# Moving the last weight of a graph network from its own node stage into the feed-forward stage

**Profiler page.** How to read it: one execution, slowest core, us unless ns; L and a number is a source line. 1 busy time by engine, 2 the same in 40 slices (tenths; PEclk the granted TensorE clock), 3 DMA queues, 4 the chain that set the end, 5 groups by cost and what they waited for, 6 DMA issues and landing times. The chain is left out here.

```text
span 5475.4 us, 68540 instructions
## 1 busy us (share of the span) xinstructions
PE 2975.7 (54%) x13524; PEld 2004.0 (37%) x13524; DVE 2763.1 (50%) x11327; ACT 2618.0 (48%) x6522; POOL 3734.3 (68%) x3336
## 2 busy tenths in 40 slices
PE   1222121000544545699996888888699993222266
PEld 1112121000333333344443444444466662222255
DVE  3443443997333333488886333333499992100056
ACT  3555554896111111477775433333377771111178
POOL 4777776787777777588887777777423226777712
PEclk8555555555766766899998999999899996555579
DMA  7434344664333333344443444444333333333388
GB/s 266 90 84 90 85 89 78 208 223 157 61 58 61 59 60 59 85 145 147 147 147 116 96 97 93 97 93 96 80 132 131 130 116 65 60 62 59 51 262 306
DMA packets 391420, 621.75 MB, mean 114 GB/s; under 512 B 91064, under 2 KB 194684, under 8 KB 389696
## 3 DMA queue, kind: packets, MB, share of 16 engines
q0 software_dynamic: 196000, 273.43, 23.7%
q1 hardware_dynamic: 188040, 313.91, 18.2%
q10 hardware_dynamic: 7320, 33.78, 1.6%
HBM read 361.02 MB, written 259.84 MB: 113 GB/s over the span
## 5 line engine op out<-in xcount | busy, mean ns | idle before, releaser
L262 POOL DMA_INDIRECT agg<-msg_out,msg_target x392 | 630.9, 1609 | 160.9 <-issue 113.3
L238 PE MATMUL att_sums<-att_val,att_same 128*128 128x130 f32 x784 | 185.0, 429 | 749.9 <-ACT att_val L432 396.5
L238 PE MATMUL msg_p_sum<-msg_msg,msg_same 128*128 128x128 f32 x1568 | 285.8, 356 | 458.9 <-DVE msg_msg L758 458.8
L282 POOL DMA_INDIRECT msg_x_src<-x,msg_idx x392 | 394.9, 1007 | 152.1 <-issue 117.9
L282 POOL DMA_INDIRECT msg_x_dst<-x,msg_idx x392 | 383.9, 979 | 119.5 <-issue 119.5
L238 PEld LDWEIGHTS msg_p_sum<-msg_msg,msg_same 128*128 128x128 f32 x1568 | 262.8, 262 | 538.0 <-DVE msg_msg L758 278.4
L238 PEld LDWEIGHTS att_sums<-att_val,att_same 128*128 128x128 f32 x784 | 172.2, 332 | 762.4 <-issue 762.4
L238 PE MATMUL conv_sums<-conv_val,conv_same 128*128 128x128 f32 x784 | 181.7, 425 | 467.0 <-ACT conv_val L1484 233.0
L881 PE MATMUL msg_p_src<-ident,msg_u 128*128 128x128 f32 x392 | 119.2, 330 | 489.5 <-DVE msg_u L780 489.5
L262 POOL DMA_INDIRECT agg<-conv_out,conv_target x196 | 314.5, 1605 | 89.2 <-issue 66.6
L262 POOL DMA_INDIRECT agg<-att_out,att_target x196 | 316.2, 1613 | 77.1 <-issue 58.3
(11 more groups left out here) (181 smaller groups left out, 10420.6 us busy)
## 6 DMA issues: line engine op xcount, KB each, us to landing
agg<-zero SPq DMA_DIRECT2D x98, 512.0 KB, 4.4
x<-gru_x POOLq DMA_DIRECT2D x98, 264.0 KB, 2.4
ff_x<-x SPq DMA_DIRECT2D x98, 264.0 KB, 2.8
x<-ff_x POOLq DMA_DIRECT2D x98, 262.0 KB, 2.5
nconv_x<-x SPq DMA_DIRECT2D x98, 262.0 KB, 4.9
natt_agg<-agg SPq DMA_DIRECT2D x98, 260.0 KB, 2.8
x<-natt_x POOLq DMA_DIRECT2D x98, 260.0 KB, 2.8
gru_x<-x SPq DMA_DIRECT2D x98, 260.0 KB, 3.4
```

Of the source, the lines that this page charges most:

```text
L238: product = nc.tensor.matmul(sums[:, j, 0:columns], K.same[:, s, i, (j - first) * P:(j - first + 1) * P], rows[:, s, i, :], start=(i == fi ...
L262: pool.indirect_dma_start(table[:, :], bass.IndirectOffsetOnAxis(ap=K.target[:, s, j:j + 1], axis=0), out[:, s, j, :], None, compute_op=AL ...
L282: pool.indirect_dma_start(rows[:, s, j, :], None, source[:, :], bass.IndirectOffsetOnAxis(ap=K.idx[:, s, at + j:at + j + 1], axis=0)).then ...
```

**Old kernel.**

| what | value |
| --- | --- |
| median of 3 runs | 5467.95 us (5465.2 to 5472.89) |
| the profiled execution, its time / its span | 5477.05 us / 5475.4 us |
| busy share of the span: PE, DVE, ACT, POOL | 54%, 50%, 48%, 68% |
| DRAM read, written | 361.02 MB, 259.84 MB |
| conv's indirect adds, 196 | 314.5 us on POOL, mean 1605 ns |
| node attention, 1000 to 1250 us: store of isq_all, L621 on DVE, 71 times | 11.3 us, mean 159 ns |

**Computes.**

```python
h = jnp.maximum(_layernorm(x, axis=-1), 0.0)
# _L3_gnn_ref(h, edge_index, W):
deg = segment_sum(ones, row, num_segments=n_nodes)
inv_sqrt = rsqrt(deg + 1.0)
xs = h * inv_sqrt[:, None]
agg = segment_sum(xs[col], row, num_segments=n_nodes) + xs
out = agg * inv_sqrt[:, None]
x = x + jnp.matmul(out, W.T)
```

**Patch.** ff gives each group, once its new rows x3 and their norm are known, three more steps: Relu of the normed rows, scaled by the inverse root of the degree (`own`); a transpose; the product with the last weight (`xw`). It stores `xw` for the edges, and stores `x3 + isq * xw` as the result's first summand straight into the output. conv gathers rows of `xw`, sums equal keys with no Relu, scales the sums by the inverse root of the degree of the edge's target and adds them into the output. nconv and its table, and the clearing of that table in the second message stage, are gone. x1 has one column more, from which the first message stage keeps the factor for each edge (`isq_src`).

```diff
@@ nodes_attention, offset_of_x1
+                nc.vector.tensor_scalar(x1[:, s, :, D + 2], isq_all[:, bass.ds(T * g, T)], 0.0, None, ALU.add)
@@ edges_message
-                if clears is not None:
-                    sp.dma_start(block_of(clears, g), c["zero"][:, 0:clears.shape[2]]).then_inc(cleared, 16)
...
+                if not two:
+                    last = nc.vector.tensor_scalar(isq_src[:, bass.ds(T * g, T)], x_src[:, s, :, D + 2], 0.0, None,
+                                                   ALU.add)
@@ nodes_feedforward, vector
+            def results(g, k, s):
+                dve.wait_ge(xw_ready, g + 1)
+                if past(g, RING):
+                    dve.wait_ge(res_out[s], 16 * k)
+                for j in range(T):
+                    last = nc.vector.scalar_tensor_tensor(res[:, s, j, :], xw[:, s, j, :], isq[:, s, j:j + 1],
+                                                          x3[:, s, j, :], ALU.mult, ALU.add)
+                last.then_inc(res_ready, 1)
...
                 leak(g, s)
+                if past(g, 6):
+                    results(g - 6, *before(k, s, 6))
@@ nodes_feedforward, scalar
+            def own_rows(g, s):
+                act.wait_ge(off3_ready, g + 1)
+                if past(g, 2):
+                    act.wait_ge(own_flipped, g - 1)
+                for j in range(T):
+                    last = nc.scalar.activation(own[:, s % 2, j, :], x3[:, s, j, :], ACT.Relu,
+                                                scale=scale3[:, s % 2, j:j + 1], bias=off3[:, s % 2, j:j + 1])
+                last.then_inc(own_ready, 1)
+
+            def own_flip_out(g, s):
+                act.wait_ge(own_flipped, g + 1)
+                if past(g, 2):
+                    act.wait_ge(w_made, g - 1)
+                nc.scalar.activation(own_t[:, s % 2, :], p_own[:, :], ACT.Copy).then_inc(own_t_ready, 1)
+
+            def products(g, k, s):
+                act.wait_ge(w_made, g + 1)
...
+                nc.scalar.activation(xw[:, s, :, :], p_w[:, :, :], ACT.Copy).then_inc(xw_ready, 1)
+
             def step(g, k, s):
                 hidden(g, s)
                 if ahead(g, groups, 1):
                     flip_out(g + 1, (s + 1) % RING)
+                if past(g, 4):
+                    own_flip_out(g - 4, (s - 4) % RING)
                 if ahead(g, groups, 2):
                     root(g + 2, (s + 2) % RING)
                     normalise(g + 2, (s + 2) % RING)
                 if past(g, 2):
                     root3(g - 2, (s - 2) % RING)
+                if past(g, 3):
+                    own_rows(g - 3, (s - 3) % RING)
+                if past(g, 5):
+                    products(g - 5, *before(k, s, 5))
@@ nodes_feedforward, tensor
                 if ahead(g, groups, 1):
                     flip(g + 1, (s + 1) % RING)
+                if past(g, 4):
+                    own_flip(g - 4, (s - 4) % RING)
+                if past(g, 5):
+                    weigh(g - 5, (s - 5) % RING)
                 if past(g, 1):
                     outputs(g - 1, (s - 1) % RING)
@@ edges_convolution
+            def sums_out(g, s):
+                dve.wait_ge(summed, g + 1)
+                if past(g, 2):
+                    dve.wait_ge(added, 16 * T * (g - 1))
+                nc.vector.tensor_tensor(out[:, s, :, :], sums[s][:, :, :],
+                                        isq_src[:, bass.ds(T * g, T)].unsqueeze(2).to_broadcast([P, T, D]),
+                                        ALU.mult).then_inc(out_ready, 1)
...
-                pe.wait_ge(val_ready, g + 1)
+                pe.wait_ge(dst_in[s], 16 * T * (k + 1))
...
-                sum_equal_keys(nc, K, s, sums[s], D, val).then_inc(summed, 1)
+                sum_equal_keys(nc, K, s, sums[s], D, x_dst).then_inc(summed, 1)
@@ build
-        edges_convolution(nc, c, x3, a["idx"], a["src_row"], agg[2], EG, targets_src)
-        nodes_convolution(nc, c, groups_of(x3, n_nodes), groups_of(agg[2], n_nodes), groups_of(a["out"], n_nodes), NG)
+        edges_convolution(nc, c, xw, a["idx"], a["src_row"], a["out"], EG, targets_src, isq_src)
```

More of the change, by code:

```diff
@@ L22 @@
 A0 = D + 2
-X1 = D + 2
+X1 = D + 3
 X2 = D + 4
-X3 = D + 3
 LN_EPS = 1e-5
@@ L677, in nodes_attention, with edges_message @@
     sc.close()
-def edges_message(nc, c, x, idx_d, row_d, attr_d, table, groups, targets_all, layer, clears):
+def edges_message(nc, c, x, idx_d, row_d, attr_d, table, groups, targets_all, layer, isq_src):
     two = layer == 2
@@ L715, in edges_message @@
     attr_in, src_in, dst_in = sc.sem2("attr_in"), sc.sem2("src_in"), sc.sem2("dst_in")
-    u_ready, cleared = sc.sem("u_ready"), sc.sem("cleared")
+    u_ready = sc.sem("u_ready")
     flipped, src_t_ready, dst_t_ready = sc.sem("flipped"), sc.sem("src_t_ready"), sc.sem("dst_t_ready")
@@ L733, in step @@
                 index_loads(sp, K, g, k, s, idx_d, row_d)
-                if clears is not None:
-                    sp.dma_start(block_of(clears, g), c["zero"][:, 0:clears.shape[2]]).then_inc(cleared, 16)
             sweep(sp, groups, step)
-            if clears is not None:
-                sp.wait_ge(cleared, 16 * groups)
         @block.gpsimd
@@ L1191, in nodes_gated, with nodes_feedforward @@
     sc.close()
-def nodes_feedforward(nc, c, x2_v, y_v, x3_v, groups, isq_all):
+def nodes_feedforward(nc, c, x2_v, y_v, xw_v, out_v, groups, isq_all):
     sc = Scope(nc, "ff")
@@ L1212, in nodes_feedforward @@
     rest = sc.sb("rest", [P, RING, T, D])
-    x3 = sc.sb("x3", [P, RING, T, X3])
+    x3 = sc.sb("x3", [P, RING, T, D])
+    isq = sc.sb("isq", [P, RING, T])
+    scale3 = sc.sb("scale3", [P, 2, T])
+    off3 = sc.sb("off3", [P, 2, T])
+    own = sc.sb("own", [P, 2, T, D])
+    own_t = sc.sb("own_t", [P, 2, W])
+    xw = sc.sb("xw", [P, RING, T, D])
+    res = sc.sb("res", [P, RING, T, D])
+    p_own = sc.ps("p_own", [P, W])
+    p_w = sc.ps("p_w", [P, T, D])
     p_t = sc.ps("p_t", [P, W])
@@ L1216, in nodes_feedforward @@
     p_o = [sc.ps(f"p_o{s}", [P, T, D]) for s in range(2)]
-    x_in, y_in, x3_out = sc.sem2("x_in", RING), sc.sem2("y_in", RING), sc.sem2("x3_out", RING)
+    x_in, y_in = sc.sem2("x_in", RING), sc.sem2("y_in", RING)
+    xw_out, res_out = sc.sem2("xw_out", RING), sc.sem2("res_out", RING)
+    off3_ready, own_ready, own_flipped = sc.sem("off3_ready"), sc.sem("own_ready"), sc.sem("own_flipped")
+    own_t_ready, w_made = sc.sem("own_t_ready"), sc.sem("w_made")
+    xw_ready, res_ready = sc.sem("xw_ready"), sc.sem("res_ready")
     std_ready, std3_ready, stats_ready = sc.sem("std_ready"), sc.sem("std3_ready"), sc.sem("stats_ready")
@@ L1223, in nodes_feedforward @@
     hid_made, pre_ready, hid_ready = sc.sem("hid_made"), sc.sem("pre_ready"), sc.sem("hid_ready")
-    biased_ready, rest_ready, out_made, x3_ready = (sc.sem("biased_ready"), sc.sem("rest_ready"),
-                                                    sc.sem("out_made"), sc.sem("x3_ready"))
+    biased_ready, rest_ready, out_made = sc.sem("biased_ready"), sc.sem("rest_ready"), sc.sem("out_made")
     with nc.Block() as block:
@@ L1241, in store @@
             def store(g, s):
-                pool.wait_ge(x3_ready, g + 1)
-                pool.dma_start(block_of(x3_v, g), x3[:, s, :, :].rearrange("p t d -> p (t d)")).then_inc(x3_out[s], 16)
+                pool.wait_ge(res_ready, g + 1)
+                pool.sem_inc(sc.ticks, 1)
+                pool.dma_start(block_of(out_v, g), res[:, s, :, :].rearrange("p t d -> p (t d)")
+                               ).then_inc(res_out[s], 16)
+                pool.wait_ge(xw_ready, g + 1)
+                pool.sem_inc(sc.ticks, 1)
+                pool.dma_start(block_of(xw_v, g), xw[:, s, :, :].rearrange("p t d -> p (t d)")).then_inc(xw_out[s], 16)
             def bias(g, k, s):
@@ L1254, in step @@
                     bias(g + 2, *after(k, s, 2))
-                if past(g, 3):
-                    store(g - 3, (s - 3) % RING)
+                if past(g, 6):
+                    store(g - 6, (s - 6) % RING)
             bias(0, 0, 0)
@@ L1259, in _ @@
             sweep(pool, groups, step, RING, 2)
-            for g in (groups - 3, groups - 2, groups - 1):
+            for g in range(groups - 6, groups):
                 store(g, g % RING)
             for s in range(RING):
-                pool.wait_ge(x3_out[s], 16 * rounds_of(groups, s))
+                pool.wait_ge(xw_out[s], 16 * rounds_of(groups, s))
+                pool.wait_ge(res_out[s], 16 * rounds_of(groups, s))
         @block.vector
@@ L1270, in finish @@
                 if past(g, RING):
-                    dve.wait_ge(x3_out[s], 16 * k)
-                nc.vector.tensor_tensor(x3[:, s, :, 0:D], p_o[s % 2][:, :, :], rest[:, s, :, :],
+                    dve.wait_ge(res_out[s], 16 * k)
+                nc.vector.tensor_tensor(x3[:, s, :, :], p_o[s % 2][:, :, :], rest[:, s, :, :],
                                         ALU.add).then_inc(sum_ready, 1)
```

(157 more changed lines are left out.)

**Estimate beforehand.** The prediction took ScalarE to bound the changed feed-forward stage at about 8.4 us a group. Its sum: 5468 - 275 + 225 + 12 + 15 - 5 = 5440 us, range 5365 to 5515.

**Effect.** New time over old: 1.007, so slower.

The changed kernel takes 5503.94 us (median of 4 runs, 5500.34 to 5508.15) against 5466.57 us for the kernel before on the same chip: ratio 1.007, 95% interval 1.0054 to 1.0086. It is slower by about 37 us, though a whole stage is gone.

What follows compares the result with a forecast made beforehand.

Steps and rivals of the forecast that it cites:

- the node-attention stage, full on DVE, gets one 159 ns operation per group: 15 us: Node attention: one added DVE operation per group costs only its own busy time on a full engine, 15 us in all.
- The removed stage: End of the kernel: the node stage, from shortly before 5200 us to 5475.4 us, goes, saving about 275 us.
- The feed-forward stage: Feed-forward: the new steps cost 2.3 us in each of 98 groups, 225 us, plus some 12 us of drain.
- the drain: Feed-forward: the deeper pipeline takes some 12 us more to empty at the end.
- ACT as the bound at 8.4 us a group: Feed-forward: ScalarE's work of 7.4 us and 0.9 us of waiting set a group at about 8.4 us, from 6.1.
- its wait for the offset: Feed-forward: ScalarE keeps waiting 0.9 us a group for the layer norm's offset, which DVE makes only after ScalarE's root.
- the wait for the leak: Feed-forward: the 0.65 us a group that ScalarE waits for DVE's leak should vanish.
- its forecast sum of 6.9 us: Feed-forward: DVE's work per group, 5.7 us before plus 1.2 us for four new sums, below ScalarE's.
- with the clears gone: Second message stage: dropping the table clears leaves it off its bound, about 5 us less.
- The edge stage kept its time: Edge stage: time unchanged, since GpSimd's indirect transfers fill most of it and their number and row length change little.
- The strongest way to the other side: Feed-forward: in-order engines tied together more often make a group 9.4 us, giving back 325 us; kernel 5540 us; slower 0.25.

**Why the prediction was wrong.**

It forecast 5440 us, 28 us less than before; the kernel took 5503.94 us, 37 us more. The time lies in the forecast range, the direction is wrong.

**The main cause: one small operation in a stage that the change hardly touches.** The prediction's step "the node-attention stage, full on DVE, gets one 159 ns operation per group: 15 us" failed. The stage lost 138 us (362.3 to 500.1 us), a group going from 3.5 to 5.0 us. The copy of the inverse root of the degree into a new column of x1 takes 158 ns, as priced, but it delays DVE's next operation by 0.07 to 0.08 us, and that puts it behind the start of a 1.2 us GpSimd add that then holds it. From then on the two engines keep an order in which DVE is held about twice a group for about 1 us each (the two operations on four elements per row had means of 334 and 159 ns before, 991 and 1040 ns after). Four runs show it: with that copy left out of the changed kernel it took 5368.69 us; with nothing but the copy and its column added to the kernel before, that took 5603.18 us, 139 us more; with the copy kept and GpSimd's add made to wait until DVE had passed, the changed kernel took 5386.02 us; and with a reciprocal in the copy's place, which is not itself held, 5509.46 us. The prediction counted the operation's busy time on a full engine and did not ask what a shift would do to an order in which two engines hold each other.

**The removed stage.** Forecast 275 us less, measured 262.1. The start of the node stage had been read as just before 5200 us; conv's last adds ran on past it (the last starts at 5204.8 us), the node stage's first load starts at 5213.4, and that tail stays.

**The feed-forward stage.** Forecast 237 us more with the drain, measured 154.0. The step that failed is ACT as the bound at 8.4 us a group (7.4 of work and 0.9 of waiting, which make 8.3); a group took 7.6 us. ACT's terms were over-sized: its work is about 6.8 us, since new evictions of 0.59 us start only 0.48 us ahead of their successors, and its wait for the offset shrank from 0.92 to 0.73 us. That wait did stay and the wait for the leak vanished, as forecast. What set the group was DVE, which had hardly any idle time left: its forecast sum of 6.9 us held a copy of four elements at the 0.16 us that it took before, and after the change the copy lasted 1443 ns, to the end of GpSimd's bias add (the layer norm's offset, held before, went from 613 to 162 ns). Leaving that copy out brought the group to 7.35 us and the stage from 765.2 to 742.2 us; halving the new products on PE brought nothing (764.6 us). Without the copy ACT's 6.9 us of work and its wait of 0.46 us make up the group, the form of sum that had been forecast, with smaller terms.

**What the errors add up to.** Node attention cost 123 us more than forecast, ff 83 us less, and the removed stage gave back 13 us less. That the time still lies in the forecast range is luck. With the copy left out the kernel took 5368.69 us, 96 us less than the kernel before beside it; with node attention at its forecast 15 us the change would thus have gained an estimated 80 us.

**The rest.** The stretch between node attention and ff, with the clears gone, became 4.7 us shorter (5 forecast), but not for the reason given: the part that holds the second message stage, from the gated node stage's last store to ff's first load, went from 939.4 to 938.9 us, and 3.5 us of the difference lie in the gated node stage (first load to last store, 736.4 to 732.9 us), which got no new step and lost none. The edge stage kept its time (+1.2 us). The strongest way to the other side was named as engines tied together in ff, a group there taking 9.4 us; such an effect of order did turn the sign, but in another stage.

**What to carry to other kernels.**

On a DVE that works beside GpSimd adds, price an added operation by where it puts its successors against the start of those adds, and look in the timeline for small operations that end when a GpSimd operation ends: their busy time is a wait. Where two engines hold each other, try to fix the order with a semaphore: here one wait more gave back 118 us of 5504. A stage that a change touches with a single small operation deserves the same look as the one that it rebuilds.

**What the runs showed of the hardware.**

- The same stage ran at two speeds with the order of DVE and GpSimd: 5.0 us a group in the changed kernel, 3.7 us with the same operations and one wait more (3.5 us in the kernel before). Both kernels began it in the slow order; the kernel before left it in the step at 994 us by 0.07 us, the changed one never did.
- In node attention a start 0.01 us behind a GpSimd add's start passed (an operation with two SBUF inputs, 0.15 us); starts 0.06 to 0.08 us behind one were held until it ended (1.14 to 1.23 us, for four elements per row). In ff a copy was held that showed a start 0.14 us ahead of the add, so the order of the starts alone does not tell it everywhere.
- Reciprocals ran through such an add: before the change one that started 0.38 us behind it, at 994.31 us, took 0.14 us.
- The page counts the hold as busy time of the engine that is held: DVE showed 49.9 of 50 us in the stretch in which it did 259 instructions, against 49.2 us for 360.
